# The routing's rows are made by GpSimd instead of VectorE during the attention

## The diff under test

For sequences whose rows are made inside an attention, the two TENSOR_SCALARs and the index copy run in GpSimd's program, behind its normalisation of step 4 and ahead of that step's scatter, no longer in VectorE's program. The last sequence's rows, made in the block stage, stay on VectorE.

```diff
--- before.py
+++ after.py
@@ -655,8 +655,6 @@
                     dve_stats(dve, X, (hp - 2) * CH, CH, G_START + hp - 2)
                 if hp == 4 and not final:
                     dve_normalise(dve, b + 1)
-                if hp == 4 and routed:
-                    dve_route_rows(dve, b - 1, 1 - odd)
 
         def zeros(n):
             return ZERO[:, :].unsqueeze(1).to_broadcast([128, n, N])
@@ -676,6 +674,8 @@
                     pool_rstd(pool, (hp - 3) * CH, CH, G_START + hp - 3)
                 if hp == 3 and routed:
                     pool_rstd(pool, (b - 1) * QB, QB, G_ATT + b - 1)
+                if hp == 4 and routed:
+                    route_rows(pool, b - 1, 1 - odd)
                 if hp == 7 and routed:
                     route_choice(pool, b - 1)
                 if hp == 0 and routed == 2:
@@ -730,15 +730,15 @@
         DC, PC = 2, 7
         CHOSEN = 4
 
-        def dve_route_rows(dve, r, odd):
-
-            dve.wait_ge(s("rstd_ready"), G_ATT + r + 1)
-            dve.wait_ge(s(f"xg_done{odd}"), 16 + 16 * QB * (r - odd))
+        def route_rows(eng, r, odd):
+
+            eng.wait_ge(s("rstd_ready"), G_ATT + r + 1)
+            eng.wait_ge(s(f"xg_done{odd}"), 16 + 16 * QB * (r - odd))
             for t in range(QB):
-                dve.tensor_scalar(PAY[odd][:, t, :, 0:D], X[:, ds(r * N + t * D, D)].unsqueeze(1).to_broadcast([128, 2, D]),
+                eng.tensor_scalar(PAY[odd][:, t, :, 0:D], X[:, ds(r * N + t * D, D)].unsqueeze(1).to_broadcast([128, 2, D]),
                                   MV[:, ds(r * QB + t, 1), 0:1].rearrange("p a c -> p (a c)"),
                                   RSTD[:, ds(r * QB + t, 1)], ALU.subtract, ALU.mult)
-            dve.tensor_copy(PAY[odd][:, :, :, D + 1:D + 2].bitcast(i32), IDXC[:, ds(r * QB, QB), :].unsqueeze(3)
+            eng.tensor_copy(PAY[odd][:, :, :, D + 1:D + 2].bitcast(i32), IDXC[:, ds(r * QB, QB), :].unsqueeze(3)
                             ).then_inc(s("pay_ready"), 1)
 
         def pe_route_transposed(pe, r, bank, col, pay):
@@ -1136,7 +1136,7 @@
                     dve_route_slots(dve, last - 1, bR, N + D)
                     route_slots(dve, last - 1, PAY[0], PIDX[0])
                 if i == 2:
-                    dve_route_rows(dve, last, 1)
+                    route_rows(dve, last, 1)
                 if i == 4:
                     dve_route_choice(dve, last, bR)
                     route_choice(dve, last)
```

## The program it belongs to

```python
x = x + jnp.tanh(g_xattn[0]) * _L0_xattn_ref(_layernorm(x, axis=-1), ctx_1024, ctx_1024, ...)
x = x + jnp.tanh(g_ffn[0]) * _L0_ffn_ref(_layernorm(x, axis=-1), ...)

def _layernorm(x, axis=-1, eps=1e-05):
    m = jnp.mean(x, axis=axis, keepdims=True)
    v = jnp.var(x, axis=axis, keepdims=True)
    return (x - m) / jnp.sqrt(v + eps)

def _L0_ffn_ref(x, W1, b1, W2, b2, Wr, br):
    logits = xf @ Wr + br
    topk_val, topk_idx = jax.lax.top_k(logits, K)
    scores = jax.nn.softmax(topk_val, axis=-1)
    ...
```

## The kernel as it stood

| | before |
|---|---|
| median of 3 runs | 688.4 us (686.52 to 689.12) |
| the profiled execution: time, span | 690.0 us, 688.3 us |
| mean granted TensorE clock | 0.924 |
| TensorE matmul busy | 552.0 us (80%) |
| VectorE busy | 415.3 us (60%) |
| GpSimd busy | 351.4 us (51%) |
| ScalarE busy | 345.8 us (50%) |
| L738, VectorE, the rows | x16, median 420 ns |
| L741, VectorE, the index column | x8, median 158 ns |

### Profiler output for the unedited kernel

One profiled execution on the slowest core, in us unless ns is written; L12 is line 12 of the kernel. 1 busy time (PEld: TensorE's weight loads), 2 busy tenths in 40 slices (PEclk: granted clock), 3 DMA queues, 4 the chain that ended last, 5 costly groups with the idle time before them and its releaser, 6 DMA issues. The chain is left out here.

```text
span 688.3 us, 14326 instructions
## 1 busy us (share of the span) xinstructions
PE 552.0 (80%) x3822; PEld 434.4 (63%) x3822; DVE 415.3 (60%) x1813; ACT 345.8 (50%) x1154; POOL 351.4 (51%) x590
## 2 busy tenths in 40 slices
PE   2978879889898989887968899817888971888990
PEld 2756657667776767675746677615776751676770
DVE  3565756666566665757546666528875777562333
ACT  2646546556565655565533555505664420445660
POOL 6344435656565564645626666532411457367551
PEclk9999999999999999999988999956999995689996
DMA  8008930086101000000021233051100001223305
GB/s 271 22 1 287 381 151 6 14 315 249 28 8 34 1 17 25 13 21 5 13 60 36 84 91 90 28 171 29 31 1 1 1 24 42 56 78 86 87 32 183
DMA packets 44166, 52.89 MB, mean 77 GB/s; under 512 B 5507, under 2 KB 28310, under 8 KB 43962
## 3 DMA queue, kind: packets, MB, share of 16 engines
q1 hardware_dynamic: 30266, 29.99, 14.3%
q10 hardware_dynamic: 9120, 12.99, 5.4%
q0 software_dynamic: 4704, 9.00, 3.8%
HBM read 24.35 MB, written 28.52 MB: 77 GB/s over the span
## 5 line engine op out<-in xcount | busy, mean ns | idle before, releaser
L670 POOL TENSOR_SCALAR ARENA<-ARENA,RCP 128x128 f32<-128x128 f32 (+1 forms) x256 | 107.6, 437 | 144.2 <-DVE RCP L635 144.2
L524 ACT ACTIVATE ARENA<-ARENA,NEGM 128x128 f32<-128x128 f32 (+1 forms) x256 | 114.1, 447 | 127.8 <-DVE NEGM L613 127.8
L613 DVE CUSTOM_DVE_ANT_0 ARENA<-bank,MB 128x128 f32<-128x128 f32 (+1 forms) x256 | 75.8, 351 | 16.1 <-PE bank L347 14.8
L726 POOL TENSOR_TENSOR RSTD<-MV,HALF 128x4 f32<-128x4 f32 (+1 forms) x32 | 31.2, 976 | 88.2 <-DVE MV L720 88.1
L324 PE MATMUL bank<-SPLITS 128*128 128x256 f32 x384 | 64.3, 305 | 12.1 <-DVE SPLITS L578 11.2
L324 PEld LDWEIGHTS bank<-SPLITS 128*128 128x128 f32 x384 | 50.9, 194 | 32.8 <-issue 18.6
L347 PE MATMUL bank<-ARENA 64*128 64x128 f32 (+1 forms) x512 | 60.8, 357 | 9.3 <-ACT ARENA L475 9.2
L635 DVE RECIPROCAL RCP<-RSUM 128x4 f32<-128x4 f32 x64 | 11.4, 178 | 91.3 <-ACT ARENA L524 90.4
L531 DVE COPY ARENA<-bank 128x384 f32<-128x384 f32 x128 | 63.4, 537 | 3.4 <-PE bank L357 3.4
L376 PE MATMUL bank<-ARENA 128*64 128x256 f32 (+1 forms) x512 | 57.7, 347 | 7.4 <-DVE ARENA L531 6.0
L357 PE MATMUL bank<-ident,ARENA 128*128 128x128 f32 x384 | 56.0, 282 | 1.3 <-POOL ARENA L670 0.6
(11 more groups left out here) (279 smaller groups left out, 1250.6 us busy)
## 6 DMA issues: line engine op xcount, KB each, us to landing
slots<-WT ACTq DMA_DIRECT2D x1, 8840.0 KB, 27.4
slots<-WT SPq DMA_DIRECT2D x1, 8320.0 KB, 30.5
RAW<-slots SPq DMA_DIRECT2D x39, 65.0 KB, 1.8
OWN<-slots SPq DMA_DIRECT2D x39, 65.0 KB, 1.9
W1RAW<-in_L_ffn_W SPq DMA_DIRECT2D x8, 256.0 KB, 2.7
OWN<-in_L_ffn_b SPq DMA_DIRECT2D x1, 2048.0 KB, 30.6
CS<-in_ctx SPq DMA_DIRECT2D x8, 128.0 KB, 2.6
X<-in_x ACTq DMA_DIRECT2D x4, 256.0 KB, 11.3
```

Source lines behind the costliest of these rows:

```text
L524: act.activation(SP[k][:, c:c + w], SP[k][:, c:c + w], ACT.Exp, bias=NEGM[k][:, i:i + 1], scale=-1.0, accum_out=RSUM[k][:, i:i + 1]).then_ ...
L613: dve.tensor_tensor_reduce(out=SP[k][:, c:c + w], in0=bS[i // 2][:, q * T:q * T + w], in1=m, scale=-DH ** -0.5, scalar=HUGE, op0=ALU.add, ...
L670: last = pool.tensor_scalar(SP[k][:, c:c + w], SP[k][:, c:c + w], RCP[k][:, i:i + 1], 1.0, ALU.mult, ALU.mult)
```

## A guess before measuring

The prediction took TensorE to bound the kernel where the change acts. A net 0.5 to 0.6 us for each of six attentions, 3 to 3.6 us, with nothing for the seventh and last rows, gave 691.6 us, range 688.3 to 695.3.

## On the chip

New time over old: 1.0284, so slower.

The changed kernel took 706.03 us (median of 4 runs, 703.52 to 709.54) and the kernel before 687.46 us (median of 4, 683.09 to 689.12). The ratio is 1.0284 with a 95% interval of 1.0217 to 1.0351: slower by about 19 us.

What follows compares the result with a forecast made beforehand.

Steps and rivals of the forecast that it cites:

- TensorE bounds the kernel there, and the end of the rows counts, not VectorE's relief: Between 150 and 200 us: TensorE busy 46.27 of 50 us; it waits for rows, though VectorE's reductions could start 1 us earlier.
- A 128x256 TENSOR_SCALAR takes GpSimd 483 ns: Moved row work on GpSimd: two such ops and one 188 ns integer op make 1.15 us, ending at 170.1 to 170.3.
- 0.7 us was forecast: TensorE's stall of about 1.3 us before transposing the rows, in six of seven attentions, grows by about 0.7 us.
- Nothing behind it swallows the stall, a part returns at the attention's end, where TensorE waits 1.48 us for VectorE's split: After the rows: no later wait absorbs the stall; part returns at the 1.48 us wait, whose chain slips less than TensorE.
- 0.5 to 0.6 us net for each of six attentions: Six attentions with a stall: net loss after the part returned at each end, together 3 to 3.6 us.
- The seventh attention had no stall, so it counts as nothing: Seventh attention that makes rows: TensorE had no stall there, so its added loss was counted as nothing.
- the forecast of 3.2 us: Whole kernel: net loss over six attentions, counted in the prediction as 3 to 3.6 us, for a time of 691.6 us.

## Looking back

### Why the prediction was wrong

The main cause of the measured outcome: GpSimd takes 1218 ns for each of the two subtract-and-multiply ops that make the rows, and TensorE needs those rows right then. Its wait for them grew from 1.3 to 3.3 us in six attentions, and from nothing to 3.3 us in the seventh. Behind most of these waits TensorE then ran for some 3.4 us at half its clock. With the same ops on the same engine one step earlier the kernel took 683.96 us, against 686.29 us of the kernel before. With ops that only multiply (they leave out the mean) and take 472 ns, at the change's own place, it took 692.74 us, against 685.29 us.

- "TensorE bounds the kernel there, and the end of the rows counts, not VectorE's relief": right. VectorE's reductions started 1 us earlier, and nothing came of it. With VectorE's row work put back beside GpSimd's, two attentions with two stretches at half clock each took 44.23 and 44.31 us, a like one of the changed kernel 44.30.
- "A 128x256 TENSOR_SCALAR takes GpSimd 483 ns": this is the step that failed. The 483 ns were read from the normalisation, which multiplies by one operand and by 1.0. The moved op subtracts and then multiplies. A probe with the moved op on contiguous data took 1208 ns, one with two multiplications by the same operands 573 ns, one with the normalisation's operations in the rows' layout 504 ns. Same name, same shape, another pair of operations, 2.5 times the time. Two ops were counted as 0.97 us and took 2.44 us, so the wait grew by 2.0 us, where 0.7 us was forecast.
- The Trainium skill, "GPSIMD Engine Reference", section 4.1 (Engine selection), advises VectorE for elementwise work and calls one-input ops on GpSimd roughly line-rate. Of the probes the multiply form agrees roughly, 504 ns against 420 ns for VectorE's row op; the subtract-multiply form, 1218 ns against 420 ns, does not, and there the measurement decides.
- "Nothing behind it swallows the stall, a part returns at the attention's end, where TensorE waits 1.48 us for VectorE's split": right that a part returns there, wrong in what gives it. At the full clock 2.0 us of wait made an attention 1.7 us longer, so 0.3 us came back, but the wait for the split was 1.57 us and gave nothing; TensorE merely reached it 0.4 us sooner after the attention's last matmuls.
- "0.5 to 0.6 us net for each of six attentions": too much, even with the right op. With ops of 472 ns the wait for the rows grew from 1.32 to 1.79 us, and an attention at the full clock took 40.06 us in place of 39.90, 0.16 us more.
- "The seventh attention had no stall, so it counts as nothing": wrong. It had no wait before; it had one of 3.29 us after, and even with the 472 ns ops one of 1.74 us. What that cost is not seen by itself: the stretch from the end of the sixth of these attentions to the last sequence's rows grew by 0.6 us only, but its granted clock was 0.98 after and 0.92 before.
- Not counted at all: the granted clock. Behind five of the seven long waits TensorE ran some 3.4 us at 0.50 of its clock, 1.2 GHz, and then at 2.4 GHz again, and an attention with one such stretch took 43.19 us instead of 41.59. With TensorE kept at work by 18 useless transposes in the wait, three attentions kept the full clock at 41.5 us each, and the kernel took 699.20 us against 685.29 us, a ratio of 1.0178 in place of 1.0284, with intervals that just touch. That puts roughly 5 to 7 of the 19 us on the clock and 12 to 14 on the late rows. By the Trainium skill, "TensorE: Matmul & The Clock Gate", section Terms, time throttled to half costs about half of itself, by which 3.4 us would cost an estimated 1.7 us. The trace agrees with 1.6 us for one stretch; a second one in the same attention cost 1.1 us.
- With the op at the size the forecast used, the ratio was 1.0088 (1.0053 to 1.0123), that is 3.6 to 8.4 us over the kernel before. So the size of the op explains 11 to 13 us of the 19. That the forecast of 3.2 us comes near to what is left is partly luck: six times 0.16 us is 1 us, and the rest stands in terms that the forecast put at nothing, the seventh attention's wait and the clock, in shares that no run shows.

### What to carry to other kernels

Take the price of an op on GpSimd from a row with the same pair of operations: the shape and the name do not carry it. Before moving work off an engine that is not the limit, find who consumes it and when; an op three times slower made the kernel 0.4% faster where it had a step of slack, and 2.8% slower where TensorE stood waiting. A wait of a few microseconds on TensorE can have a second price in the clock behind it: here 2 us of added wait made an attention 1.7 us longer at the full clock, 3.3 us with one stretch at half the clock and 4.4 us with two.

### What the runs showed of the hardware that was not expected

- GpSimd's TENSOR_SCALAR on 128x256 f32, by its operations: multiply-multiply or multiply-add 468 to 574 ns; subtract-multiply 1139 to 1261 ns; one operation alone 927 and 933 ns, for the multiplication as well. Operands per partition (573 against 504), doubled input and the rows' stride (573 against 574) matter little. But for the row op itself and the multiply-multiply op that replaced it (14 times each), each form was seen once or twice. Why was not tested.
- TensorE's granted clock did not fall after every wait of 3.3 us: in the changed kernel's attention of 41.59 us it stayed at 1.00. It fell in attentions whose longest wait was 1.8 us as well, and in one of the kernel before whose longest wait was 1.48 us. Waits of 3.3 us were followed by a fall in 11 of 14 cases, and in none of 7 where useless transposes left 1.27 us or less of them idle. What decides it was not settled.
